# First expert layer: who issues the load of each tile's second weights

**Trace summary.** How to read it: one execution, slowest core, us unless ns; L and a number is a source line. 1 busy time by engine, 2 the same in 40 slices (tenths; PEclk the granted TensorE clock), 3 DMA queues, 4 the chain that set the end, 5 groups by cost and what they waited for, 6 DMA issues and landing times. The chain is left out here.

```text
span 994.1 us, 16366 instructions
## 1 busy us (share of the span) xinstructions
PE 806.0 (81%) x5736; PEld 698.9 (70%) x5736; DVE 591.0 (59%) x1425; ACT 465.4 (47%) x909; POOL 347.2 (35%) x347
## 2 busy tenths in 40 slices
PE   3078888887999799889952699989999833999995
PEld 2046565664637699888951589989989833999995
DVE  5535545532461356455551678788998577777773
ACT  0012444442321567666750255555555323778881
POOL 4536223120173011222243444347374430143333
PEclk8555999997895799999985799999999866999998
DMA  7169566430031699989947000001010106587863
GB/s 239 20 133 144 111 130 132 109 77 1 1 122 48 214 341 335 319 296 323 328 163 170 0 1 1 1 10 36 11 43 10 43 25 213 162 244 236 237 176 38
DMA packets 63041, 130.28 MB, mean 131 GB/s; under 512 B 13652, under 2 KB 49505, under 8 KB 53248
## 3 DMA queue, kind: packets, MB, share of 16 engines
q1 hardware_dynamic: 42480, 107.92, 32.4%
q0 software_dynamic: 20208, 20.21, 12.2%
q10 hardware_dynamic: 288, 1.31, 0.3%
HBM read 105.45 MB, written 25.80 MB: 132 GB/s over the span
## 5 line engine op out<-in xcount | busy, mean ns | idle before, releaser
L155 PE MATMUL PS<-w_high,e_hT_high 128*128 128x256 f32 x376 | 109.2, 290 | 3.7 <-DVE e_hT_low L999 3.7
L155 PE MATMUL PS<-w_low,e_hT_high 128*128 128x256 f32 x376 | 106.6, 284 | 0.0
L155 PE MATMUL PS<-w_high,e_hT_low 128*128 128x256 f32 x376 | 106.5, 283 | 0.0
L2264 POOL DMA_INDIRECT out<-keyval,e_to x24 | 49.8, 2073 | 119.2 <-DVE keyval L2317 105.2
L1764 POOL TENSOR_TENSOR rn<-ss,half_neg 128x16 f32<-128x16 f32 x16 | 46.6, 2916 | 92.5 <-DVE ss L1876 92.5
L155 PEld LDWEIGHTS PS<-w_high,e_hT_high 128*128 128x128 f32 x376 | 72.0, 192 | 4.4 <-issue 3.9
L155 PEld LDWEIGHTS PS<-w_low,e_hT_high 128*128 128x128 f32 x376 | 72.1, 192 | 0.0
L155 PEld LDWEIGHTS PS<-w_high,e_hT_low 128*128 128x128 f32 x376 | 72.1, 192 | 0.0
L985 POOL TENSOR_TENSOR e_seen<-half_neg 128x1 f32 (+1 forms) x23 | 13.9, 605 | 165.0 <-DVE e_y L1029 165.0
L559 PE MATMUL PS<-keys,q_high 128*128 128x308 f32 x128 | 53.4, 466 | 18.2 <-DVE peak L727 14.6
L2274 DVE TENSOR_TENSOR w_low<-w_sb,w_high 128x2048 fp32r<-128x2048 f32 x22 | 50.3, 2289 | 26.2 <-ACT w_high L2222 26.2
(11 more groups left out here) (297 smaller groups left out, 2385.7 us busy)
## 6 DMA issues: line engine op xcount, KB each, us to landing
w_sb<-in_e0w SPq DMA_DIRECT2D x24, 1024.0 KB, 7.2
w_sb<-in_e1w SPq DMA_DIRECT2D x23, 1024.0 KB, 5.6
e_w_other<-in_e0w SPq DMA_DIRECT2D x22, 1024.0 KB, 5.6
stack<-q_dram POOLq DMA_DIRECT2D x48, 128.0 KB, 4.9
slots<-zeros SPq DMA_DIRECT2D x6, 520.0 KB, 6.4
e_rows<-slots SPq DMA_DIRECT2D x12, 260.0 KB, 6.9
e_rows<-slots SPq DMA_DIRECT2D x23, 128.5 KB, 3.0
e_b_sb<-in_e0b SPq DMA_DIRECT2D x23, 128.0 KB, 3.6
```

Source lines behind the costliest of these rows:

```text
L155: ins = nc.tensor.matmul(out, left(a), right(b), start=first and n == 0, stop=last and n == 2)
L2264: nc.gpsimd.indirect_dma_start(out=k.out, out_offset=bass.IndirectOffsetOnAxis(ap=to[:, i, n:n + 1], axis=0), in_=y[:, i % Y_RING, n, :], ...
```

**Starting point.**

| what | value |
|---|---|
| median of three runs | 996.28 us |
| profiled execution, its own time | 995.94 us |
| its span in the profile | 994.1 us |
| TensorE busy over the span | 806.0 us (81%) |
| ScalarE busy over the span | 465.4 us (47%) |
| DMA issues of the sync queue, first experts, weights into `w_sb`, x24 | 1024.0 KB, 7.2 us to landing |
| the same into `e_w_other`, x22 | 1024.0 KB, 5.6 us to landing |

**Reference program.**

```python
def _L0_ffn_ref(x, wr, br, w1, b1, w2, b2):
    B, S, H, F, E = (4, 512, 256, 1024, 8)
    scores = jnp.einsum('bsh,he->bse', x, wr) + br
    expert_id = jnp.argmax(scores, axis=-1)
    h = jnp.einsum('bsh,ehf->ebsf', x, w1) + b1[:, None, None, :]
    h = jax.nn.gelu(h, approximate=False)
    y = jnp.einsum('ebsf,efh->ebsh', h, w2) + b2[:, None, None, :]
    one_hot = jax.nn.one_hot(expert_id, E, dtype=x.dtype)
    out = jnp.einsum('ebsh,bse->bsh', y, one_hot)
    return out
...
x = x + _L0_ffn_ref(_layernorm(x, axis=-1), L0_ffn_wr, L0_ffn_br, L0_ffn_w1, L0_ffn_b1, L0_ffn_w2, L0_ffn_b2)
```

**Patch.** The second weights of tile i+2 are issued by ScalarE, on its own DMA queue, after the GELU of tile i and ahead of the rounding of the second weights of tile i+1. Those of tile 1 are issued by ScalarE when the stage begins. ScalarE reads the number of the tile's expert into a register for this. The sync engine no longer waits for `w2_ready`. Buffers, bytes and arithmetic stay as they are.

```diff
@@ sync engine @@
-                def load_weights(ring, name, arrived, r, e):
-                    sp.dma_start(ring[r][:, :, :], k.ap[name][bass.ds(e, 1), :, :, :]
-                                 .rearrange("a p c f -> p (a c) f")).then_inc(arrived[r], 16)
...
                     if n != 0:
                         at_least(sp, upped, HB * after(i, 2))
-                        load_weights(w1_ring, "e0w1", w1_in, r, e)
-                        at_least(sp, w2_ready, after(i, 2))
-                        load_weights(w2_ring, "e0w2", w2_in, r, e)
+                        sp.dma_start(w1_ring[r][:, :, :], k.ap["e0w1"][bass.ds(e, 1), :, :, :]
+                                     .rearrange("a p c f -> p (a c) f")).then_inc(w1_in[r], 16)
                     at_least(sp, bent, HB * after(i, 2))
@@ ScalarE @@
+                def load_w2_next(i):
+                    j, r = i
+                    e = expert_of_tile(k, act, 2 * j + r)
+                    at_least(act, w2_ready, after(i, 2))
+                    act.dma_start(w2_ring[r][:, :, :], k.ap["e0w2"][bass.ds(e, 1), :, :, :]
+                                  .rearrange("a p c d -> p (a c) d")).then_inc(w2_in[r], 16)
...
                 def tile(i, n):
                     bend(i, n)
+                    if n is None or n + 2 < count:
+                        load_w2_next((i[0] + 1, i[1]))
                     if n != count - 1:
                         high_w2(behind(i))
...
+                load_w2_next((0, 1))
                 high_w2((0, 0))
```

**Outcome.** New time over old: 1.0179, so slower.

The kernel became slower. It takes 1011.51 us, the median of four runs (1008.89 to 1014.11), against 995.73 us before in the same four comparisons. The ratio is 1.0179, with a 95% interval from 1.0127 to 1.0232. Every ratio here is estimated over the single executions, those of a slower state left out, so it is not the quotient of the two medians. The profiled execution has a span of 1011.4 us, 17.3 us more than the 994.1 us before.

The account below looks back on a forecast made before the run. TensorE was taken as nearly the limit, its gaps made by waits for second weights; 164 us would become 153, 11 us less, cut to about 8 us for shared bandwidth, giving 988 us, range 981.5 to 994.5.

Parts of the forecast that it names:

- What bounds the stage: First expert layer, 336 to 500 us: TensorE nearly the limit, 14.8 us of gaps made by waits through the second weights.
- What the change moves: Second weights issued right after the GELU, starting at about 407.5, 1.2 us earlier, for about 1 us more on ScalarE.
- The first weights now have a competitor: Bandwidth shared between both weights in the stage was to cut the gain from 11 us to about 8 us.
- the possible 11: At the TensorE share of 340 to 360 us, 149.19 us of work take 153 us, 11 us less than 164.
- The 8 us gain: Gain counted on in the first expert layer: about 8 us of the 11 us that the 340 to 360 stretch suggested.
- The way to the other side: Delayed first weights and ScalarE's extra 1 us: half a microsecond per tile over 22 tiles, 1007 us; slower had chance 0.11.
- That the stage's time reaches the end: Nothing behind the stage overlaps it, so its gain of about 8 us reaches the kernel's end.

**Why the prediction was wrong.**

**The main cause.** The change made the kernel slower, by a ratio of 1.0179 (1.0127 to 1.0232; medians of 1011.51 and 995.73 us), because ScalarE's 1 MB load of second weights goes out 0.39 us ahead of the 128.5 KB load of the next tile's rows, which the sync engine issues. The rows then land in 6.3 us in place of 3.1, in the middle case. TensorE transposes them ahead of down(i-1), the second product of an earlier tile, so down is late, and with it the rounding of the next second weights, the low part, y, the second bias and the next rows, which the sync engine issues behind the wait for y. This ring takes 16.70 us per pair of tiles where a pair took 15.44, and the same order at the stage's beginning costs 3.25 us more. After three of TensorE's waits for rows its granted clock also fell to 0.50 for about 3 us, and a down took 4.60 us in place of 3.11. With the rows issued ahead of the wait for y and nothing else changed, the kernel took 990.7 us, 0.47% less than the kernel before the change. With the change this edit is worth 2.26 points and without it 0.93, so of the 1.79 points lost 1.33, give or take 0.7, hang on the late rows. That share is the least certain number here. A kernel that differs from the changed one only in one issue at the stage's beginning lost 1.06 points, and with that as the loss the share is 0.60, give or take 0.7. That late rows alone can cost time is shown without the change: issued behind the first weights, they landed in 5.3 us and the old kernel became 0.46% slower (0.11 to 0.82).

**What bounds the stage: half right.** The prediction took the wait for second weights for the ring that makes TensorE's gaps, by way of the GELU and down. That ring was real, and its 45.3 us of ScalarE's waits fell to 2.9 us. It reached TensorE by another way: 8.5 of the 14.8 us of gaps ended with VectorE's copy of the transposed rows, which VectorE does behind the low part of the second weights, and that became 2.6 us. But it was not the only ring of that length. The wait for y and the second bias also gates the rows, and the slack of the rows was nearly used up: before the change 4.0 us of waits, summed over TensorE's matmuls and weight loads, already ended with them, and merely issuing them earlier in the old kernel took it from 992.62 to 984.1 us. After the change TensorE's matmuls alone waited 20.4 us for rows.

**What the change moves: right in size, not followed to its end; this is the step that failed.** The second weights were to go out 1.2 us earlier, against the row load, and in the trace they went from 1.0 us behind the rows' issue (about 408.7 against 407.69) to 0.39 us ahead of it. The prediction used the rows' issue time only as a mark in the chain. By the prediction's own figures (407.5 against 407.69) the megabyte would go just ahead of the rows. It put the effect of that on the rows at nothing, and it was 3.2 us of landing time on a load that TensorE waits for.

**"The first weights now have a competitor": the wrong neighbour.** The 3 us taken off the possible 11 for shared bandwidth were meant for the first weights. TensorE does wait for those, but it shows only with the rows out of the way: with the rows issued early it waited 14.0 us for them between 336 and 500 us, against 1.6 us with the rows early and without the change. There the change costs 0.46 points, some 4.6 us, with intervals that overlap. That these two belong together was not tested by itself. The Trainium skill, DMA: Bandwidth & Descriptors, section "Issuing engines are not separate DMA queues", says that transfers issued by ScalarE, the sync engine and GpSimd end up on the same 16 DMA engines and interleave. The trace agrees: the small load on the sync queue doubled its landing time, 3.1 to 6.3 us, when a megabyte was put just ahead of it on the other queue.

**The 8 us gain: failed.** It was taken from the best 20 us of before, with TensorE busy for 19.49 and 358 GB/s. That stretch showed that the engines can run so, not that the waits left would let them. After the change, the same stretch has 16.17 us and 289 GB/s.

**The way to the other side: right direction, wrong mechanism.** The prediction also named a way to a slower kernel: ScalarE's extra 1 us per tile and late first weights, half a microsecond a tile, 1007 us. The size was near by luck. But with a 4 KB bias issued by ScalarE at the same place, and all weights left on the sync queue, the kernel took 992.93 us, ratio 1.0007 (0.9974 to 1.004) to before. The issue on ScalarE costs nothing that shows, and late first weights were not what TensorE waited for (1.0 us between 336 and 500).

**That the stage's time reaches the end: right.** The stage grew by 17.3 us in the trace, and the span by 17.3 us.

**What stays open.** TensorE's granted clock was 1.00 between 336 and 500 us before and 0.95 after; it fell to 0.50 behind waits for rows of 3.25, 1.94 and 2.14 us, and stayed up behind one of 2.12. Matmuls took 140.40 us for 1125 there against 149.19 for 1240, which is 4.5 ns more for each, at most 5.6 us for 1240. It came with the gaps, and no run separates it from them. With ScalarE's issue moved behind its rounding, the rows landed in 2.8 us and TensorE did not wait for them, but the kernel still took 1002.07 us, ratio 1.0107 (1.0058 to 1.0157). Its trace suggests a new ring over one tile, from the issue of the second weights to the rounding that awaits them (8.33 us in one turn); this was not tested.

**What to carry to other kernels.**

Before a large load is issued earlier or from another engine, list the small loads issued within a microsecond of its new place, and ask who waits for them: here the ring closed over 128.5 KB, not over the megabytes. A wait that ends last hides others that are nearly as long; look at what the freed engine waits for next, and price a ring by its length (here 15.44 us for two tiles before and 16.70 after), not by the sum of the waits. A small load that a busy engine needs early belongs ahead of the waits that serve another purpose: moving the rows ahead of the wait for y took the old kernel from 992.62 to 984.1 us.

**What the runs showed of the hardware.**

- A second queue gave a small load no way around a large one. With 1 MB issued 0.39 us ahead on ScalarE's queue, 128.5 KB on the sync queue landed in 6.3 us in the middle case; with the megabyte 2.34 us behind it, in 2.8 us; with a megabyte 0.5 us ahead on the same queue, in 5.3 us; with megabytes 0.59 us behind on the same queue, as before the change, in 3.1 us.
- ScalarE issues a transfer that follows a copy in its program while the copy still runs: 0.89 us into a copy of 1.91 us (322.69 against 321.80). So moving an issue one instruction down moved it by less than the instruction's time, and it stayed 0.12 us ahead of the rows.
- A register read and an issue on ScalarE, 21 times in the stage, cost nothing measurable beside its GELUs (ratio 1.0007, 0.9974 to 1.004), with the same issue taken off the sync engine.
- Short waits of TensorE can cost twice. Behind a wait of 3.25 us for rows its granted clock was 0.50 from 368 to 371 us and down took 4.60 us in place of 3.11; behind a wait of 3.71 us for first weights, with the rows issued early, 32 matmuls took 6.69 us in place of 3.83.
